# Loading a 64-image conv/attention kernel's constants: one queue and one semaphore, or two queues and three semaphores

**Profiler page.** One profiled execution on the slowest core, in us unless ns is written; L12 is line 12 of the kernel. 1 busy time (PEld: TensorE's weight loads), 2 busy tenths in 40 slices (PEclk: granted clock), 3 DMA queues, 4 the chain that ended last, 5 costly groups with the idle time before them and its releaser, 6 DMA issues. The chain is left out here.

```text
span 6596.4 us, 130244 instructions
## 1 busy us (share of the span) xinstructions
PE 6265.0 (95%) x47744; PEld 4326.6 (66%) x47744; DVE 4390.2 (67%) x14119; ACT 3614.3 (55%) x8525; POOL 2423.5 (37%) x2576
## 2 busy tenths in 40 slices
PE   4899999999999999999989999999999999999986
PEld 3666666666666666666666666666666666666664
DVE  1567666676667667667666676676677666666664
ACT  2455555555555555555555555555555555555553
POOL 3333343343343343343333433433433333333420
PEclk9999999999999999999999999999999999999996
DMA  4232332332332332332332332332332332333320
GB/s 100 50 75 60 69 79 60 69 79 60 69 79 60 69 79 60 69 79 60 69 73 55 77 75 56 77 76 55 77 77 54 77 73 58 77 67 63 78 44 6
DMA packets 775593, 443.58 MB, mean 67 GB/s; under 512 B 383985, under 2 KB 762115, under 8 KB 774946
## 3 DMA queue, kind: packets, MB, share of 16 engines
q1 hardware_dynamic: 774946, 435.15, 31.3%
HBM read 23.76 MB, written 19.27 MB: 7 GB/s over the span
## 5 line engine op out<-in xcount | busy, mean ns | idle before, releaser
L1486 POOL TENSOR_TENSOR wmat<-c_diag,kerg 128x320 f32<-128x320 f32 x2304 | 2073.9, 933 | 2643.5 <-issue 1230.4
L491 PE MATMUL PA<-hR,wmat 128*64 128x196 f32 x23040 | 2203.9, 335 | 75.8 <-PEq L1517 59.2
L491 PEld LDWEIGHTS PA<-hR,wmat 128*64 128x64 f32 x23040 | 1539.5, 136 | 696.9 <-issue 426.2
L554 PE MATMUL PB<-accC,wps 128*96 128x448 f32 (+3 forms) x1280 | 477.5, 515 | 16.0 <-DVE wps L1163 16.0
L871 ACT ACTIVATE accR<-PA 128x392 f32<-128x392 f32 x576 | 286.0, 497 | 335.9 <-PE PA L491 326.6
L520 PE MATMUL PA<-xcur,c_exp_w 96*128 96x392 f32 x1024 | 432.2, 538 | 7.6 <-ACT h1p L881 1.3
L881 ACT ACTIVATE h1p<-PA,bn 128x392 f32<-128x392 f32 x512 | 338.4, 677 | 175.6 <-PE PA L520 169.4
L1505 POOL TENSOR_TENSOR v<-enh,x 96x784 f32<-96x784 f32 x64 | 120.1, 1877 | 787.5 <-DVE enh L1380 787.5
L937 ACT ACTIVATE room<-PD 128x784 f16<-128x784 f32 x320 | 262.8, 821 | 256.2 <-PE PD L458 256.2
L1342 DVE TENSOR_TENSOR big<-PC,c_mask 112x308 f32<-112x308 f32 (+2 forms) x448 | 200.4, 447 | 304.2 <-PE PC L699 304.2
L554 PEld LDWEIGHTS PB<-accC,wps 128*96 128x96 f32 (+1 forms) x1280 | 192.0, 165 | 307.0 <-issue 207.9
(11 more groups left out here) (229 smaller groups left out, 11340.7 us busy)
## 6 DMA issues: line engine op xcount, KB each, us to landing
hR<-h1p SPq DMA_DIRECT2D x1024, 106.0 KB, 2.3
hR<-h1p SPq DMA_DIRECT2D x512, 212.0 KB, 4.9
accC<-accR SPq DMA_DIRECT2D x512, 196.0 KB, 3.5
hR<-h1x SPq DMA_DIRECT2D x512, 53.0 KB, 4.5
kerg<-kernp SPq DMA_DIRECT2D x512, 50.0 KB, 2.4
xcur<-in_x SPq DMA_DIRECT2D x64, 294.0 KB, 5.1
out_dram<-xw SPq DMA_DIRECT2D x64, 294.0 KB, 6.3
accC<-accR SPq DMA_DIRECT2D x128, 98.0 KB, 2.6
```

The costliest lines, as they stand in the source:

```text
L491: ins = pe.matmul(PA[64 * t:64 * t + 64, bank("C", q), p % 2 * CW:(p % 2 + 1) * CW], wmat[:, p % WSLOTS, t, dx].rearrange("p c r -> p (c r ...
L554: m = pe.matmul(PB[0:C, r, 0:ACOL[r]], wps[0:kept, n, :], data, start=(n == 0), stop=(n == NB - 1))
L1486: m = gp.tensor_tensor(wmat[:, p % WSLOTS, t], cst["diag"][:].unsqueeze(1).unsqueeze(3).to_broadcast([128, K5, GC, ROUT]), taps.unsqueeze( ...
```

**Old kernel.**

| what | value |
|---|---|
| time, median of 3 runs | 6609.43 us (6603.54 to 6613.01) |
| the profiled execution's own time | 6598.47 us |
| its span | 6596.4 us |
| PE busy in it | 6265.0 us, 95% |
| DVE busy in it | 4390.2 us, 67% |
| ACT busy in it | 3614.3 us, 55% |
| POOL busy in it | 2423.5 us, 37% |
| first instruction of image 0 (DVE, the pooling) | 50.98 us into the span |

**Task.**

```
x: (64, 96, 28, 28) f32
def _bn(y, g, b, m, v):                     # bn1, bn2, bn3, and alike for the spectral layer
    inv = g * rsqrt(v + EPS)
    return (y - m) * inv + b
rw   = softmax(router(mean(x)))             # r_w1, r_b1, r_w2, r_b2
out  = silu(_bn(einsum('oc,bchw->bohw', exp_w, x), *bn1))
kern = einsum('be,eckl->bckl', rw, dw_w)
out  = silu(_bn(dwconv_per_sample(out, kern), *bn2))
...
def _qlinear(x, W, b):                      # q0_*, q1_*
    y = q_acc(einsum('bsk,nk->bsn', q_mul(x), q_mul(W)))
    return q_acc(y + q_mul(b))
```

**Modification.** SyncE now issues the five norms' tables, the five weights that only the set-up reads, and 13 constants that are used first. ScalarE issues the other 20 constants, ahead of its square roots. The norms' tables have a semaphore of their own, the set-up's weights and the quantisation biases have another, and everything else stays on the old one. VectorE waits for the norms' tables, and later for the weights and biases; GpSimd waits for the weights and biases. SyncE waits for everything that counts on the old semaphore before the block ends.

```diff
--- before.py
+++ after.py
@@ -215,6 +215,8 @@
 
 
         s_load = ctx.enter_context(nc.semaphore("constants_loaded"))
+        s_norms = ctx.enter_context(nc.semaphore("norms_loaded"))
+        s_setup = ctx.enter_context(nc.semaphore("setup_loaded"))
         s_first = ctx.enter_context(nc.semaphore("first_image_loaded"))
         s_set = ctx.enter_context(nc.semaphore("dve_setup"))
         s_act = ctx.enter_context(nc.semaphore("act_setup"))
@@ -223,10 +225,11 @@
             @block.sync
             def _(sp):
                 sp.dma_start(xcur[:], io["x"][0]).then_inc(s_first, 16)
-                for name in CONSTS:
+                for name in NORMS + SETUP_ONLY[1:] + FIRST_USED:
                     to = cst[name] if name in SETUP_ONLY else cst[name][:]
-                    sp.dma_start(to, io[name]).then_inc(s_load, 16)
+                    sp.dma_start(to, io[name]).then_inc(s_norms if name in NORMS else s_setup if name in SETUP_ONLY or name in BIASES else s_load, 16)
                 sp.wait_ge(s_first, 16)
+                sp.wait_ge(s_load, 16 * (len(CONSTS) - len(set(SETUP_ONLY + BIASES + NORMS))))
 
             @block.gpsimd
             def _(gp):
@@ -236,7 +239,7 @@
                     gp.memset(tile, value).then_inc(s_pool, 1)
                     steps += 1
                     gp.wait_ge(s_pool, steps)
-                gp.wait_ge(s_load, 16 * len(CONSTS))
+                gp.wait_ge(s_setup, 16 * len(SETUP_ONLY[1:] + BIASES))
                 for l in (0, 1):
                     for quantised, w in ((w1q[l], cst[f"q{l}_w1"]), (w2q[l], cst[f"q{l}_w2"])):
                         gp.tensor_copy(quantised[:], w, saturate=False).then_inc(s_pool, 1)
@@ -247,6 +250,9 @@
 
             @block.scalar
             def _(act):
+                for name in CONSTS:
+                    if name not in NORMS + SETUP_ONLY + FIRST_USED:
+                        act.dma_start(cst[name][:], io[name]).then_inc(s_load, 16)
                 for n, (name, to, eps) in enumerate(norms):
                     act.wait_ge(s_set, 2 + n)
                     act.activation(to[:, 1, :], to[:, 0, :], ACT.Sqrt).then_inc(s_act, 1)
@@ -257,7 +263,7 @@
                 dve.memset(eps5[:], 1e-5)
                 dve.memset(shiftb[:], 0.5 * NORM_SHIFT * 0.6931471805599453).then_inc(s_set, 1)
                 count = 1
-                dve.wait_ge(s_load, 16 * len(CONSTS))
+                dve.wait_ge(s_norms, 16 * len(NORMS))
                 for name, to, eps in norms:
                     dve.tensor_scalar(to[:, 0, :], cst[name][:, 3, :], eps, None, ALU.add).then_inc(s_set, 1)
                     count += 1
@@ -278,6 +284,7 @@
                     step(dve.tensor_tensor(f, src[:, 2, :], to[:, 0, :], ALU.mult))
                     step(dve.tensor_tensor(to[:, 1, :], src[:, 1, :], f, ALU.subtract))
 
+                dve.wait_ge(s_setup, 16 * len(SETUP_ONLY[1:] + BIASES))
                 step(dve.tensor_tensor(wf1[:], cst["f_w1"], bnw[:, 0, :], ALU.mult))
                 step(dve.tensor_copy(wf1[C:C + 1, :], bnw[C:C + 1, 1, :]))
                 for l in (0, 1):
@@ -1546,6 +1553,9 @@
 TOTALS = {s.split("*")[0]: int((s + "*1").split("*")[1]) for s in SEMS}
 
 SETUP_ONLY = ("bnw", "f_w1", "q0_w1", "q0_w2", "q1_w1", "q1_w2")
+NORMS = ("bn1", "bn2", "bn3", "bnf", "bnw")
+BIASES = ("q0_b1", "q0_b2", "q1_b1", "q1_b2")
+FIRST_USED = BIASES + ("r_w1", "r_b1", "r_w2", "r_b2", "exp_w", "dw", "diag", "ident", "mask")
 
 CONSTS = {
     "r_w1": [C, RED], "r_b1": [RED, 1], "r_w2": [RED, EXPERTS], "r_b2": [128, EXPERTS],
```

**Effect.** Run time stayed within half a per cent, down by 0.21%.

| kernel | median | runs | ratio to before, 95% interval |
|---|---|---|---|
| before | 6605.09 us | 12 | |
| changed | 6590.96 us | 12 | 0.9979 (0.997 to 0.9987) |

The medians are 14.1 us apart and the ratio is worth 13.9 us (0.0021 x 6605.09), with an interval from 8.6 to 19.8 us. The changed kernel is faster by 0.21% (0.13 to 0.30%). The profiled execution took 6584.08 us, its span is 6582.2 us.

A forecast was written before the change was run, and what follows sets the result against it. The prediction took the set-up as not overlapped and the pipeline behind it, TensorE 95% busy, as unchanged. Ending the set-up at 31 instead of 50.4 us saves about 19.5: 6609.4 - 19.5 = 6590 us, range 6578 to 6603.

The forecast's parts named there:

- The set-up gains or loses one for one: Set-up before image 0: nothing overlaps it, so what it gains or loses reaches the end about one for one.
- The chain can run during the load: VectorE's set-up steps, 8.9 us: they start when the small norm tables are there, instead of after the last load.
- ScalarE's square roots behind its 20 issues: ScalarE in the set-up: its square roots wait behind 20 issues of its own, which cost it 9.4 us.
- forecast 24 with all the stalls, less with half: End of ScalarE's issuing: near 24 us if it inherits all 13 us of stalls.
- The set-up ends at 31 us: End of the set-up before image 0: 31 us instead of 50.4, saving about 19.5 us.
- the existing stalls, 13 us: Issuing of the loads before: 44 issues should take 21 us but took 34, as some stood still.
- free room that a second queue would use: Loading: the rate was often under 70 GB/s against a peak of 399, so a second queue should help.
- The time: Whole kernel: 6590 us, range 6578 to 6603, with chance 0.72 for faster by over 0.2%.

**Why the total came out as predicted, and one term did not.**

The main cause of the gain is that VectorE's dependent chain of set-up steps no longer stands behind the last load. Image 0 starts 11.7 us earlier (39.29 instead of 50.98 us), and the kernel is 13.9 us faster (8.6 to 19.8). Of the 11.7 us, 6.1 are steps that now run while loads are still under way, and 5.6 come from what VectorE waits for last landing earlier (35.90 us, where all loads had landed at 41.52). With both queues kept but one semaphore for all loads, image 0 started at 47.87 us, so 8.6 of the 11.7 us hang on the separate semaphores; with these and the new order on SyncE's queue alone it started at 40.90 us, so 10.1 us need no second queue. Each start comes from one execution.

- **The set-up gains or loses one for one.** This held as far as the runs can tell. In four variants the start of image 0 moved by 3.1, 10.1, 12.3 and 28.1 us, and the times by 0.7, 7.9, 13.2 and 27 us by their ratios; the changed kernel has 11.7 and 13.9. Each movement lies within the interval of its time, but these are 11 to 18 us wide.
- **The chain can run during the load.** This held in part. It started at 21.75 us instead of 41.52, ran for 6.2 us, stood still for 8.00 us until the weights and biases had landed, and ended with 3 us of steps that were still exposed.
- **ScalarE's square roots behind its 20 issues.** They cost nothing here. ScalarE was done issuing at 20.5 us (forecast 24 with all the stalls, less with half), and the norms' last table, `bnw`, landed for VectorE only at 21.75. With the 97-row tables split they did show: VectorE started at 9.25 us and then stood 2.2 us for the first square root, as ScalarE issued until 10.5 us; it did not delay image 0, since the last load ended that set-up.
- **The set-up ends at 31 us.** This is the term that was mis-sized: the saving was put at 19.5 us, and the traces have 11.7. The step that failed gave the existing stalls, 13 us, to ScalarE alone, all or half, left SyncE's queue without any, and let VectorE's chain run through once it had begun. ScalarE's part was about right: its 20 issues take 19.8 us instead of 9.4, so 10.4 us are stalls. But SyncE's 24 issues take 32.1 us (0.74 to 32.80) instead of the 11.3 that 0.47 us each would take, so 20.8 us of stalls are on SyncE. The weights and biases that it issues landed only at 35.90 us, and VectorE's chain stood still for 8.00 us, a wait that the sum does not have. Without it the chain, which ended at 38.76 us, would have ended at about 30.8. The low rate of the loads had been read as free room that a second queue would use. It was instead one DMA engine at work (share 0.07, 25 GB/s, from 8 to 16 us) on tables of 97 rows; the new order puts the largest of them near the front of SyncE's queue, ahead of what VectorE and GpSimd wait for.
- **That this was the tables of 97 rows is shown.** With these three loaded as 96 rows and 1 row and nothing else changed, the rate from 8 to 16 us was 228 GB/s, the rows of the largest table moved from 6.8 to 8.5 us instead of from 7.4 to 21.5, image 0 started at 22.88 us, and the kernel was 27 us faster than before (18 to 36). Without these stalls, then, even the forecast's 31 us was too late. In the kernel before, the same edit alone moved the start from 50.98 to 38.68 us.
- **The time.** 6590 us was forecast and 6590.96 measured. The agreement is partly luck: 11.7 us from the trace, instead of 19.5, would have given 6597.7 from the 6609.43 us that were known then. The median of the kernel before was 6605.09 us when it had been timed again, 4.3 us lower, and the medians differ by 2.4 us more than the set-up explains, within the scatter of the runs. That the gain is over 0.2%, as the forecast had it, is not settled by a ratio with an interval from 0.13 to 0.30%.

The Trainium skill, page DMA: Bandwidth & Descriptors, section "Why a DMA increments its semaphore by 16 and not by 1", says that a transfer is spread over the largest number of engines up to 16 that divides the outer dimension of both sides. By that rule 97 rows use one engine and 96 rows use sixteen; the trace agrees, with a DMA share of 0.07 before the split and 1.08 after it. The same page, section "Issuing engines are not separate DMA queues", says that issuing from several engines saves only the time to issue. The runs agree, with less than that: 20 issues take 9.4 us at 0.47 us each, and with the same order and semaphores the second queue moved image 0 by 1.6 us.

What stays open is which part of the stalls belongs to `bnw` alone, as no run split one table only; how many outstanding loads a queue takes before an issue stands still, as no run varied that; and what the order of the loads and the separate semaphores are each worth alone, as every run with the separate semaphores also had the new order.

**What to carry to other kernels.**

When a set-up's loads look slow, look at the DMA share before adding a queue: a rate of 25 GB/s at a share of 0.07 means that one engine moves a table while everything else waits, and loading 97 rows as 96 and 1 moved the start of image 0 from 51 to 39 us in one kernel and from 39 to 23 us in another. A chain of dependent set-up steps should wait only for the tables that it reads, and these should be issued first. In this kernel such changes came through to the end about one for one, since nothing overlaps the set-up, but they are 0.2 to 0.4% of the whole.

**What the runs showed of the hardware.**

- An issue can stand still behind a slow transfer of its own queue. In the changed kernel ScalarE's issue of `w_q` stood for 9.47 us right behind `w_kv`, a table of 97 rows, and SyncE's of `f_w1` for 5.44 us right behind `bnw`, another; with the 97-row tables split they took 0.32 us each. Whether a slow transfer of one queue also holds the other queue's issues is not shown, as both queues had a table of 97 rows.
- A second queue added standing issues. With the same order of loads and the same semaphores, 44 issues on one queue stood for 10.8 us in all (31.5 us instead of 20.7); on two queues SyncE's stood for 20.8 us and ScalarE's for 10.4, in part at the same time.
- Once the tables were split, the issues no longer held the loading. SyncE's last issue ended at 13.3 us and it then waited 9.1 us for the last load, while the 16 engines moved 216 to 220 GB/s at shares of 0.98 and then 0.70 from 12 to 20 us.
